# Phase one of a two-layer decoder: the mixer of one batch woven slot by slot with the cross attention and experts of the batch before it

**Profiler page.** One profiled execution on the slowest core, in us unless ns is written; L12 is line 12 of the kernel. 1 busy time (PEld: TensorE's weight loads), 2 busy tenths in 40 slices (PEclk: granted clock), 3 DMA queues, 4 the chain that ended last, 5 costly groups with the idle time before them and its releaser, 6 DMA issues. The chain is left out here.

```text
span 1799.3 us, 23492 instructions
## 1 busy us (share of the span) xinstructions
PE 1208.7 (67%) x7112; PEld 724.7 (40%) x7112; DVE 1113.9 (62%) x3528; ACT 841.1 (47%) x2133; POOL 187.3 (10%) x334
## 2 busy tenths in 40 slices
PE   0366658775659666668656596567786877778787
PEld 0355325453336353245443263343443343335332
DVE  7956637685549586367756394925765675576534
ACT  3133637644539536367436394224443632454333
POOL 2022100040100131000401000200110020002000
PEclk9987868876869878779678797678797889789888
DMA  6000011001110001110001101000000000000000
GB/s 240 3 1 13 35 55 53 9 1 41 37 54 24 8 1 47 36 71 7 2 29 45 50 31 34 0 1 14 1 1 7 14 0 0 20 0 0 6 1 6
DMA packets 35240, 44.77 MB, mean 25 GB/s; under 512 B 13890, under 2 KB 25620, under 8 KB 34726
## 3 DMA queue, kind: packets, MB, share of 16 engines
q1 hardware_dynamic: 35110, 43.24, 7.1%
HBM read 34.90 MB, written 8.34 MB: 24 GB/s over the span
## 5 line engine op out<-in xcount | busy, mean ns | idle before, releaser
L1336 ACT ACTIVATE a_p<-a_p,a_mn 128x512 f32<-128x512 f32 x256 | 182.5, 715 | 60.8 <-DVE a_mn L1365 60.7
L1365 DVE CUSTOM_DVE_ANT_0 a_p<-ps,nbias 128x512 f32<-128x512 f32 x256 | 167.7, 684 | 60.4 <-PE ps L1289 60.0
L1297 PE MATMUL ps<-k_small,a_p 128*128 128x128 f32 x1024 | 162.5, 284 | 5.0 <-DVE a_pt L1265 3.8
L1297 PEld LDWEIGHTS ps<-k_small,a_p 128*128 128x128 f32 x1024 | 125.8, 146 | 55.6 <-issue 22.2
L1289 PE MATMUL ps<-a_ks,a_qs 72*128 72x512 bf16 x256 | 102.7, 414 | 63.1 <-DMA a_qs<-q_parts 63.1
L1002 ACT ACTIVATE c_p<-ps,c_mn 128x154 f32<-128x154 f32 x256 | 96.0, 432 | 46.5 <-DVE c_mn L1043 46.5
L2217 DVE TENSOR_TENSOR e_h<-e_h,e_g 128x512 f32<-128x512 f32 x64 | 44.0, 687 | 108.3 <-ACT e_g L2146 107.8
L1043 DVE TENSOR_REDUCE c_mn<-ps 128x2 f32<-128x308 f32 x128 | 57.4, 472 | 57.9 <-PE ps L916 57.9
L1265 DVE COPY a_pt<-ps 128x512 f32<-128x512 f32 x128 | 87.9, 687 | 4.7 <-PE ps L1297 4.7
L2138 ACT ACTIVATE e_h<-ps,k_cols 128x512 f32<-128x512 f32 x64 | 44.0, 687 | 96.2 <-PE ps L2057 87.5
L916 PE MATMUL ps<-c_ks,c_qs 72*128 72x154 bf16 x256 | 42.5, 264 | 66.9 <-DMA c_qs<-q_parts 55.0
(11 more groups left out here) (486 smaller groups left out, 2971.8 us busy)
## 6 DMA issues: line engine op xcount, KB each, us to landing
c_qs<-q_parts SPq DMA_DIRECT2D x16, 288.0 KB
a_ks<-k_parts SPq DMA_DIRECT2D x48, 96.0 KB
a_qs<-q_parts SPq DMA_DIRECT2D x16, 288.0 KB
e_ew<-in_experts SPq DMA_DIRECT2D x8, 258.0 KB, 2.7
k_fwd<-in_fwd SPq DMA_DIRECT2D x1, 2048.0 KB
k_inv<-in_inv SPq DMA_DIRECT2D x1, 2048.0 KB
e_ew<-in_experts SPq DMA_DIRECT2D x8, 256.0 KB, 3.9
q_parts<-c_qparts SPq DMA_DIRECT2D x4, 384.0 KB, 2.6
```

The costliest lines, as they stand in the source:

```text
L1297: mm = eng.transpose(ps[:, 4 + n % 3, k * P:(k + 1) * P], p[:, n % 8, k * P:(k + 1) * P], K["ident"])
L1336: eng.activation(p[:, n % 8, :], p[:, n % 8, :], ACT.Exp, bias=mn[:, n:n + 1], scale=-1.0, accum_out=rs[:, t, h:h + 1]).then_inc(s["p"], 1)
L1365: eng.tensor_tensor_reduce(p[:, n % 8, :], ps[:, g, :], K["nbias"][:, at:at + S], 1.0, 3.0e38, ALU.add, ALU.min, mn[:, n:n + 1]).then_inc( ...
```

**Timings so far.**

- median of 3 executions: 1792.85 us (1789.74 to 1798.13)
- the profiled execution: 1801.06 us, span 1799.3 us
- PE busy: 1208.7 us (67%)
- DVE busy: 1113.9 us (62%)
- ACT busy: 841.1 us (47%)
- POOL busy: 187.3 us (10%)

**Reference program.**

```python
for b in range(4):                       # phase one
    x = norm(x[b] + mixer(x[b]))         # projections, rotation, chunked scan over 4 chunks of 128, gate
    x = norm(x + cross(x, ctx[b]))       # 16 heads of 8, 154 context tokens
    x = norm(x + experts(x))             # top 2 of 8 by the mean of the tokens, 128 -> 512 -> 128
    contexts[b] = self_attention(x)      # 16 heads of 8, 512 x 512, time bias
    middle[b] = x
K = 2 * einsum('dn,dnl->dl', dC, powers).real
Kf = rfft(K, n=1024)                     # the kernel spectrum, used in phase two
... # phase two: the rest of layer 1 per batch
```

**Change tried.** The four stages stay, in another order. The mixer of batch 0 runs alone after a first load of the tables it needs. A loop of three passes then runs one block that holds the mixer of batch b+1 and the cross attention and experts of batch b, and behind it the self attention of batch b. The last block holds the kernel spectrum and the cross attention and experts of batch 3, and self attention of batch 3 follows. For that, mixer, cross attention, experts and spectrum are written as generators that yield slot numbers. `merged` (kept) orders the slots of the programs by the share of each program's estimated time that is over, and `weave` (kept) issues every engine's instructions in that one order:

```diff
+A_SEMS = ("small proj raw ssq ss rstd ne ex ln1 sp lam adt v q ang qc qn w theta fr trig zx zr sin cosr bh ch ch2 ltd ltm e1 "
+          "le dg xw lw cumbc btr ctr bt ct cg cb mt y st hst hdec xy tg out " + norm_names("mx"))
+MIXER = ([("small", 4.0), ("gates", 5.0), ("dt", 5.0), ("cum", 5.0), ("theta", 4.0), ("bh", 4.0), ("rot", 6.0),
+          ("turn", 5.0), ("dif", 4.0), ("le", 3.0)]
+         + [(f"{part}{c}", us) for c in range(T) for part, us in (("B ", 2.5), ("K ", 3.5), ("G ", 2.5))]
+         + [("gated", 4.0), ("in", 3.0), ("stats", 2.5), ("apply", 2.5), ("emit", 2.0)])
+MIXER_AT = {name: i for i, (name, _) in enumerate(MIXER)}
...
+def mixer_stage(K, ps, C, xin, X, s, fetch_next, others_done):
+
+    L = C["L"]
...
+    M0, M1, M2, M3 = 4, 5, 6, 7
+    SUMS = (M1, M2, M0, M3)
+    post = norm_of(K, L, s, "mx", (M0, M1), (M0, M1), X)
...
+        for c in range(T):
+            yield MIXER_AT[f"B {c}"]
+            if c == 0:
+                eng.wait_ge(s["bh"], T + 6)
+                eng.wait_ge(s["ltd"], T)
+            else:
+                eng.wait_ge(s["mt"], c)
+            for h in range(HM):
+                mm = eng.transpose(ps[:, M2, h * P:(h + 1) * P], bh[:, c, h, :], K["ident"])
+            mm.then_inc(s["btr"], 1)
+            if c == 0:
+                eng.wait_ge(s["ch"], T + 4)
+            else:
+                eng.wait_ge(s["hst"], c)
+            for h in range(HM):
+                mm = eng.transpose(ps[:, M3, h * P:(h + 1) * P], ch[:, c, h, :], K["ident"])
+            mm.then_inc(s["ctr"], 1)
+            yield MIXER_AT[f"K {c}"]
+            eng.wait_ge(s["bt"], c + 1)
+            eng.wait_ge(s["ct"], c + 1)
+            for h in range(HM):
+                mm = eng.matmul(ps[:, M2, h * P:(h + 1) * P], bt[:, c, h, :], ct[:, c, h, :], start=True, stop=True)
+            mm.then_inc(s["cb"], 1)
...
+        yield MIXER_AT["theta"]
+        for k in range(2):
+            eng.wait_ge(s["zx"], 1 + k)
+            eng.activation(zr[:, k, :], ps[:, (M2, M0)[k], :], ACT.Copy).then_inc(s["zr"], 1)
+        yield MIXER_AT["bh"]
+        eng.wait_ge(s["trig"], 1)
+        eng.activation(sn[:, :, :], frac[:, :, :], ACT.Sin, scale=TURN).then_inc(s["sin"], 1)
+        eng.activation(co[:, :, :], frac[:, :, :], ACT.Sin, scale=TURN / 2).then_inc(s["sin"], 1)
+        eng.wait_ge(s["zr"], 2)
+        eng.activation(zr[:, :, :], zr[:, :, :], ACT.Silu).then_inc(s["sin"], 1)
+        yield MIXER_AT["rot"]
+        for k in range(2):
+            eng.wait_ge(s["zx"], 3 + k)
+            eng.activation(xd[:, k, :], ps[:, (M2, M0)[k], :], ACT.Copy, scale=K["m_dcol"][:, k:k + 1])\
...
+        difference(3)
+
+        def weigh(c):
+            eng.wait_ge(s["dg"], c + 1)
+            eng.wait_ge(s["le"], T)
+            if c < T - 1:
+                eng.wait_ge(s["xw"], 2 * c + 1)
+            for h in range(HM):
+                eng.scalar_tensor_tensor(lw[:, c, h, :], lw[:, c, h, :], w[:, c, h:h + 1], dg[:, c, h, :],
+                                         ALU.mult, ALU.add).then_inc(s["lw"], 1)
+        for c in range(T):
+            yield MIXER_AT[f"B {c}"]
+            weigh(c)
+            yield MIXER_AT[f"K {c}"]
+            eng.wait_ge(s["ct"], c + 1)
+            eng.tensor_tensor(cg[:, c, :, :], by_head(M3), e1[:, c, :, :], ALU.mult).then_inc(s["cg"], 1)
+            eng.wait_ge(s["lw"], HM * (c + 1))
+            eng.wait_ge(s["cb"], c + 1)
+            eng.tensor_tensor(lw[:, c, :, :], by_head(M2), lw[:, c, :, :], ALU.mult).then_inc(s["mt"], 1)
...
+        yield MIXER_AT["emit"]
+        if others_done:
+            eng.wait_ge(*others_done)
+        norm_output(eng, ps, post)
...
+B_SEMS = (STACK_SEMS + "proj vp bo pad sc mn p rest tm tr pt ptr pv re rex rt rtb ot out " + norm_names("cx"))
+CROSS = ([("proj", 3.0), ("split", 5.0), ("first", 8.0)] + [(f"step{n}", 1.5) for n in range(NSTEP + 6)]
+         + [("ot", 2.0), ("in", 2.5), ("stats", 2.5), ("apply", 2.5), ("emit", 2.0)])
+CROSS_AT = {name: i for i, (name, _) in enumerate(CROSS)}
...
+    SC, TURN_BANK, VALUES = (0, 1), 2, 3
+    post = norm_of(K, L, s, "cx", (2, 3), (2, 3), Y)
...
+        def scores(n):
+            j, qp, g = STEPS[n]
+            if n == 0:
+                eng.wait_ge(s["qf"], 1)
+                eng.wait_ge(s["kf"], 1)
+            if qp == 0 and g == 0:
+                eng.wait_ge(s[f"j{j}"], STACKED)
+            if n >= 2:
+                eng.wait_ge(s["p"], n - 1)
+            for i in range(2):
+                t = 2 * qp + i
+                mm = eng.matmul(ps[:, SC[n % 2], i * M:(i + 1) * M], qs[:, HG * j + g, t * P:(t + 1) * P],
+                                ks[:, HG * j + g, :], start=True, stop=True)
+            mm.then_inc(s["sc"], 1)
...
+        yield CROSS_AT["first"]
+        scores(0)
+        for n in range(NSTEP + 6):
+            yield CROSS_AT[f"step{n}"]
+            if (n + 1) % 4 in (2, 3) and n + 1 >= 6 and (n + 1) // 4 - 1 < NSTEP // 4:
+                eng.wait_ge(s["p"], min(n, NSTEP))
+                turn_rest((n + 1) // 4 - 1, (n + 1) % 2)
+            if n + 1 < NSTEP:
+                if (n + 1) % 4 in (0, 1) and n + 1 >= 8:
+                    eng.wait_ge(s["ptr"], 2 * ((n + 1) // 4 - 2) + (n + 1) % 4 + 1)
+                scores(n + 1)
+            if 0 <= n - 1 < NSTEP:
+                turn(n - 1)
...
+CHOICE = ([("mean", 3.0), ("choose", 3.0), ("weigh", 8.0)] + [(f"unit{n}", 2.2) for n in range(2 * FT + 2)]
+          + [("in", 2.5), ("stats", 2.5), ("apply", 2.5), ("emit", 2.0)])
+CHOICE_AT = {name: i for i, (name, _) in enumerate(CHOICE)}
...
+    UP, DOWN = (0, 1), (2, 3)
...
+def in_turn(first, count, second):
+
+    def joined(one, two):
+        def program(eng):
+            yield from one(eng)
+            for slot in two(eng):
+                yield slot + count
+        return program
+    return {engine: joined(first[engine], second[engine]) for engine in ("tensor", "scalar", "gpsimd", "vector", "sync")}
...
+SPECTRUM = ([("dt a", 4.0), ("dt b", 4.0), ("args", 6.0)] + table_slots(0) + [("poles", 5.0), ("zeros", 5.0)]
+            + table_slots(1) + [("up 0", 3.0), ("prod 0", 3.0), ("tail 0", 1.5)]
+            + table_slots(2) + [("up 1", 3.0), ("prod 1", 3.0), ("tail 1", 1.5)]
+            + table_slots(3) + [("up 2", 3.0), ("prod 2", 3.0), ("tail 2", 1.5)]
+            + [("up 3", 3.0), ("prod 3", 3.0), ("tail 3", 2.5), ("ks", 3.0), ("f", 8.0), ("out", 2.0)])
+SPECTRUM_AT = {name: i for i, (name, _) in enumerate(SPECTRUM)}
...
+        with ExitStack() as scope:
+            K["skew"] = keep(scope, "skew", [P, RW])
+            gate = keep(scope, "gate", [P, 1])
+            tiles = mixer_tiles(nc, scope, "mix0")
+            s_bias = semaphores(nc, scope, "bias", N_SEMS)
+            with nc.Block(no_gpsimd_drain=True) as block:
+                @block.sync
+                def _(eng):
+                    eng.dma_start(xin[:, :], I["x"][0]).then_inc(s_set["early"], 16)
+                    eng.dma_start(small[:, :], I["small"]).then_inc(s_set["early"], 16)
+                    load_tiles(eng, I, K, EARLY, s_set["early"])
+                    eng.dma_start(cols[:, :], I["cols"]).then_inc(s_set["early"], 16)
+                    eng.dma_start(rows_[:, :], bass.AP(I["rows"].tensor, 0, [[0, P], [1, NROW]]))\
+                       .then_inc(s_set["early"], 16)
+                    eng.wait_ge(s_set["early"], 16 * 6)
+
+            def loads(eng):
+                eng.dma_start(K["skew"][:, :], I["skew"]).then_inc(s_set["skew"], 16)
+                eng.dma_start(K["ctx"][:, :], I["ctx"][0]).then_inc(s_set["middle"], 16)
+                load_tiles(eng, I, K, MIDDLE, s_set["middle"])
+                eng.dma_start(s4[:, :, :], I["s4"]).then_inc(s_set["middle"], 16)
+                eng.wait_ge(s_set["middle"], 16 * (2 + len(MIDDLE)))
+            run_block(nc, merged(mixer_us, [1.0, 1.0]), mixer_of(tiles, lambda eng: fetch_x(eng, 1), None),
+                      bias_stage(K, gate, s_bias, loads, (s_set["skew"], 16)))
+        clear(s_mixer, s_bias, {"first": s_io["first"]})
+        nc.all_engine_barrier(sem_only=True)
+
+        with nc.Fori(0, B - 1) as b:
+            with ExitStack() as scope:
+                tiles = mixer_tiles(nc, scope, "mix")
+                crossing = cross_tiles(nc, scope, "c0")
+                cross = cross_of(crossing, choice_tiles(nc, scope, "ec0", crossing))
+                run_block(nc, merged(mixer_us, cross_us), mixer_of(tiles, None, cross["read"]), cross)
+                clear(s_mixer, *s_cross)
+            attn1(nc, K, ps, X, s_attn, "a1", b, contexts, parts_dram, middle,
+                  lambda eng: fetch_first(eng, (b + 2) % B, b + 1))
+            clear(s_attn, {"first": s_io["first"]})
+        mixing.close()
+        late = [n for n in WEIGHTS if n not in EARLY + MIDDLE + ("fwd", "inv")]
+        K["fwd"] = keep(stack, "k_fwd", WEIGHTS["fwd"])
+        with ExitStack() as scope:
```

(141 more changed lines are left out.)

1699 lines of the change are left out of this document (801 added, 898 removed).

**Outcome.** The edit hardly moved the run time (+0.33%).

The changed kernel takes 1801.66 us (median of 13 executions, 1797.0 to 1806.75), the kernel before 1796.15 us (13 executions beside it): ratio 1.0033 with a 95% interval of 1.0018 to 1.0048. Instead of 8% faster it is 0.3% slower. The profiled execution of the changed kernel took 1802.51 us, its span is 1800.6 us.

What follows compares the result with a forecast made beforehand. Mixer and cross attention with experts were taken as bound by hops between engines, not by an engine; interleaved, not under about 95 us. Sum: 1792.85 - 97.5 - 45.5 + 7 = 1657 us, range 1608 to 1722.

Steps and rivals of the forecast that it cites:

- the woven block of mixer, cross attention and experts: Looped block of phase one: 120 us in place of 152.5, removing 32.5 us three times, 97.5 us.
- their old lengths: Second pass of the kernel before: mixer 64.0 us, cross attention with experts 88.5 us, 152.5 us together.
- the halved banks: Score banks of the woven block: halved, it should still come near the attention's 73% PE share; no separate time given.
- the slow case: Looped blocks stay as long as their parts in series, plus added load and some 10 us of bank waits: about 1810 us.
- how full a woven block would be: Woven block, read from self attention (PE busy 71.75 of 98.0 us, 73%): DVE 74%, PE 80%.
- The strongest rival in the forecast: Woven blocks: in one fixed order, mixer waits also stop cross attention; about 1810 us, chance of slower 0.04.
- The wait for the stacked queries and keys: Phase one: PE waiting for stacked parts, 55.0 us over four passes, counted as part of the stages' idle time.
- The last block, with the kernel spectrum beside cross attention: End of phase one: 140 us in place of 185.5, a gain of 45.5 us, with DVE alone at 118 us.
- The wait for the first tables: Ahead of the first mixer: about 2.8 MB of tables, some 7 us more at 240 GB/s.
- the attention and phase two stay as they were: Self attention and phase two: both stay, with no term in the sum.

**Why the prediction was wrong.**

The forecast was 1657 us, the time 1801.66 us, and the main cause is this: the woven block of mixer, cross attention and experts was put at 120 us and takes 150.9 us, three times. Two steps of the forecast failed, and make 18 and 13 of these 31 us.

- **The parts got longer, for the most part by the division of the banks.** The forecast took the stages at their old lengths, 64.0 us for the mixer and 88.5 us for cross attention with the experts, 152.5 us. With all slots of the looped blocks put one after the other, the rewritten parts took 74.0 and 96.5 us, 18 us more. Halving cross attention's banks alone, in the kernel before, cost 41.8 us (1837.45 against 1795.66 us), 10 us a pass: its 32 steps went from 26.9 us, with ScalarE busy 97%, to 37.3 us, with ScalarE busy 75% and the matrix engine (PE) 81%, at a lower granted clock (0.74 against 0.89). Of the mixer's 10 us, 8 lie in its chunks. The first mixer, which runs alone, grew in the same way, and one run gave back half of that: with four banks it took 78.1 us, 64.0 being forecast; with two further banks for its scores and states, and each chunk's transposes ahead of the outputs of the chunk before it, 70.9 us. That the banks are the cause for the mixer in the loop is argued from this, not shown. The forecast named the halved banks and gave them no term in the sum; in the slow case it gave them 10 us in all.
- **The weave hid 20 us instead of 32.5.** The step that failed was to read how full a woven block would be from the self attention, where PE is busy 73% of the time. That is one loop with four score banks and its engines in balance: in its middle, 540 to 590 us in the kernel before, PE is busy 48.9, ScalarE 48.7 and VectorE 46.6 of 50 us, and the 73% are this full loop and the idle stretches around it. The forecast for the woven block was 80%; here PE was busy 100.6 of 150.9 us, 67%. The strongest rival in the forecast named the mechanism, one fixed order in which each wait of one stage stops the other, with a time of about 1810 us, 8 us from the measured one; the chance of anything but a gain over 0.5% was put at 0.06. That its time came so near is in part luck: it let the parts keep their lengths and the weave hide nothing, where the parts grew by 18 us and the weave hid 20. Where cross attention's steps were woven with the mixer's front, the stretch took 68.3 us, and the two alone take 36.9 and 31.7 us: nothing was hidden. With only the order made coarser, so that the steps run alone and the mixer's front lies in the wait for the stacked queries and keys, the block took 137.8 us and the kernel 1761.82 us, 40 us less; of the 13 us a block, 7 came in the last stretch, where PE's granted clock was 0.93 instead of 0.75. One burst of 6.5 us on VectorE, the mixer's rotation, kept cross attention's next row minimum waiting, and with it ScalarE (6.69 us) and PE (4.86 us). That the loop stops so soon because with two score banks it is one step ahead is argued: no run wove it with four. The Trainium skill says in "Engine vs sequencer instructions" of "PSUM — Partial Sum Buffer" that the queues of ScalarE, VectorE and GpSimd are strictly first in, first out; the trace agrees, with that row minimum starting at 409.02 us, behind the whole burst, though its scores were done at 404.06 us.

The other points:

- The wait for the stacked queries and keys, which come back from DRAM, was to be filled. It was not: 11.4 us of it stayed, for cross attention's first scores stand in the order ahead of most of the mixer. With three more mixer slots ahead of it, it was gone from PE's waits, and the block was 5 us shorter: the kernel took 1786.03 us.
- ScalarE's loads of function tables are 12 in a woven block at 1.28 us each. With one table for all functions the block took 140.0 us and the kernel 1764.75 us: 11 us a block. But the kernel before has 12 in the same stages, so the lengths that the forecast started from hold as many; whether weaving made them dearer was not measured.
- The last block, with the kernel spectrum beside cross attention, was put at 140 us and takes 175.7, with VectorE busy 108.4 us and a granted clock of 0.63. VectorE's work came out below its forecast (118 us), and no engine came near to filled: VectorE was busy 62% of the block. PE waited 16.4 us there for the stacked queries and keys, and 14.6 and 13.6 us for VectorE's and ScalarE's steps of cross attention. No run isolated this block; that its cause is the same is argued, not shown.
- The first mixer was taken at 64 us and takes 78.1. The wait for the first tables was put at 7 us more than the 7 us before, 14 us in all, and the first product starts at 10.6 us.
- That the attention and phase two stay as they were was right: 99.0 us in the second pass, and 694.9 us behind phase one against 695.5 (from the first load of phase two's input).

By terms: three blocks 93 us, the last block 36, the first mixer 14, less 3 at the start, make 140 of the 145 us between forecast and time; 3 more are the kernel before, which took 1796.15 us beside the changed one and 1792.85 us in the runs that the forecast started from. The measured outcome, no gain, is a balance. Per pass, longer parts (18 us) took back what the weave hid (20 us). What the early spectrum stage no longer costs (94 us at the front) went into the first mixer, now alone and longer, and into the last block.

**What to carry to other kernels.**

Before weaving two stages, price each of them under the banks and buffers that it keeps: a loop that runs at the speed of one engine with four banks may run at the speed of its hops with two. Then ask, for every engine, how long the longest burst of one program is, and how far ahead the other program's loop can run; where the burst was longer here, the fine weave added the two times (68.3 us woven, 36.9 and 31.7 us alone), and it was better to put a whole stretch of one stage into the other's real hole (a DMA round trip) and to leave the loop alone. The busy share of a tuned loop did not tell what a merged order of two chains would reach.

**What the hardware showed that was not expected.**

- The granted clock of PE moved with the order. Over whole executions it was about 0.82 in the kernel before and 0.79 in the changed one. The last stretch of the woven block had 232 products and 49.18 us of PE time at a granted clock of 0.75; with the coarse order, again 232 products, 42.25 us at 0.93, and the stretch fell from 61.0 to 54.4 us. In the block with the spectrum the clock was 0.63. What the clock followed was not tried.
- VectorE's products took longer where the order brought GpSimd's beside them. In the kernel with three mixer slots moved ahead, eight products of 128x128 took 5.22 us beside GpSimd, and 2.19 us in the changed kernel, where GpSimd had only short copies at that time. By timeline rows of the first, then of the second:

```profile
353.30 5.22 DVE L745 SCALAR_TENSOR_TENSOR mix_bn<-mix_raw,mix_rsd,k_rows 128x128 f32<-128x128 f32 x8
354.51 5.12 POOL L687 TENSOR_TENSOR mix_ch<-mix_bn,k_rows 128x512 f32<-128x512 f32 x4 [23.45 <-DVE mix_bn L745]
```

```profile
373.24 2.19 DVE L745 SCALAR_TENSOR_TENSOR mix_bn<-mix_raw,mix_rsd,k_rows 128x128 f32<-128x128 f32 x8
374.04 0.43 POOL L1034 COPY c_pr<-c_p 128x64 f32<-128x64 f32 x1 [0.75 <-ACT c_p L1008]
```
